# A sort split three and one, weights loaded once at the start, and loops written out

## The edit

The first load block is gone. One block now loads what sublayer 0 needs first, in pieces (q weights, batch 0 of x transposed, k, v, identity, then the rest), then the weights of nine later sublayers into buffers of their own, while the sort runs; the constant casts on GpSimd and the small preparations move into the same block. Only the masks of sublayer 7 are still loaded in it, beside its projections. The sort goes over three batches and then one; its first six steps run batch by batch. Threshold comparison, subtraction and addition of all row operations are VectorE's, woven between steps of the second sort. In the local layers the loops of TensorE, ScalarE, VectorE, GpSimd and the DMA queue are written out.

```diff
+EARLY = ("context_0", "grouped", "causal", "remembered", "fixed", "differential", "context_2", "limited", "linear")
+def place_early(nc, g, stack, io):
+    copies, homes = {}, {}
+    g.early = {}
+    def place(stage, name, shape, source, dtype=F32):
+        sbuf = room(nc, homes[EARLY.index(stage) + 1])
+        g.early[stage, name] = buffer = sbuf(f"early_{stage}_{name}", shape, dtype)
+        copies.setdefault(stage, []).append((buffer[:, :] if len(shape) == 2 else buffer[:, :, :], source))
...
+    place("linear", "qkv", [P, 3 * D], io["L3_attn_Wqkv"])
+    place("linear", "proj", [P, D], io["L3_attn_Wproj"])
+    place("linear", "columns", [P, 5], io["L3_attn_columns"])
+    place("linear", "same_head", [P, P], io["c_same_head"])
...
+    for n in "qkvo":
+        place("context_0", n, [P, D], io[f"L0_xattn_w_{n}"])
+    place("context_0", "keep", [1, B * CTX], io["mask_BxS2_if1"].rearrange("b s -> (b s)").unsqueeze(0), I32)
+    return [copy for stage in EARLY for copy in copies[stage]], homes
...
-            @block.sync
-            def _(sp):
-                for dst, src in copies:
-                    sp.dma_start(dst, src).then_inc(s["loaded"], 16)
-                sp.wait_ge(s["loaded"], 16 * len(copies))
+            if copies:
+                @block.sync
+                def _(sp):
+                    for dst, src in copies:
+                        sp.dma_start(dst, src).then_inc(s["loaded"], 16)
+                    sp.wait_ge(s["loaded"], 16 * len(copies))
...
-        load(nc, g, [(w[n][:, :], io[f"L2_xattn_W_{n}"]) for n in w] +
-             [(b_q[:, :], io["L2_xattn_b_q"].unsqueeze(1)), (b_k[:, :], io["L2_xattn_b_k"].unsqueeze(1)),
-              (b_v[:, :], io["L2_xattn_b_v"].unsqueeze(0)), (b_o[:, :], io["L2_xattn_b_o"].unsqueeze(0))] +
-             [(keep[i][:, :], io["mask_turned"][k0:k0 + kn, :]) for i, (k0, kn) in enumerate(KT_CTX)],
-             ones=(rows[:, :, :],), zeros=(mask[1][:, :],))
...
+        with nc.Block() as block:
+            @block.sync
+            def _(sp):
+                for i, (k0, kn) in enumerate(KT_CTX):
+                    sp.dma_start(keep[i][:, :], io["mask_turned"][k0:k0 + kn, :]).then_inc(fetched["keep_loaded"], 16)
...
+        project(nc, g, [Projection(w["q"], False, q_parts, b_q), Projection(w["k"], True, k_parts, b_k)],
+                Values(w["v"], True, rows, b_v))
...
+                    dve.wait_ge(fetched["keep_loaded"], 16 * len(KT_CTX))
...
+        clear(nc, fetched)
...
-    NC = len(RUNS) - 1
+def sort_order(first, count):
+    done = 0
+    for b in range(first, first + count):
+        for done, (run, apart) in enumerate(merging_steps(1, 4)):
+            yield run, apart, done, (b - first) * QT, QT
+    for run, apart in merging_steps(8, S // 2):
+        done += 1
+        yield run, apart, done, 0, count * QT
...
+    GROUPS = ((0, B - 1), (B - 1, 1))
+    LAST = len(GROUPS) - 1
+    SHORT, LONG = (2, 4), tuple(1 << i for i in range(3, S.bit_length() - 1))
+    ORDERS = [list(sort_order(*group)) for group in GROUPS]
...
-        turns = [sbuf(f"srt_{n}", [P, GT, S]) for n in "abc"]
-        ranked, sums, soft = (sbuf(f"srt_{n}", [P, GT, S]) for n in ("ranked", "sums", "soft"))
+        turns = [[sbuf(f"srt_{n}{i}", [P, count * QT, S]) for n in "ab"] for i, (_, count) in enumerate(GROUPS)]
...
-        def subtract_tau(engine, vec, n, t):
-            engine.wait_ge(s["tau_done"], n * GT + t + 1)
-            engine.wait_ge(s["shifted"], (n + 1) * GT)
-            vec.tensor_tensor(sums[:, t, :], scores_of(n)[:, t, :], sums[:, t, :],
-                              ALU.subtract).then_inc(s["diff_done"], 1)
-        def add_soft(engine, vec, n, t):
-            engine.wait_ge(s["clipped"], n * GT + t + 1)
-            engine.wait_ge(s["soft_scaled"], (n + 1) * GT)
-            vec.tensor_tensor(sums[:, t, :], sums[:, t, :], soft[:, t, :], ALU.add).then_inc(s["weights_done"], 1)
...
+                sp.dma_start(w["q"][:, :], io["L0_attn_Wq"]).then_inc(s["weights_loaded"], 16)
+                sp.dma_start(g.xT[:, 0:S], io["xT"][:, 0:S]).then_inc(s["xT_loaded0"], 16)
+                sp.dma_start(w["k"][:, :], io["L0_attn_Wk"]).then_inc(s["weights_loaded"], 16)
+                sp.dma_start(w["v"][:, :], io["L0_attn_Wv"]).then_inc(s["weights_loaded"], 16)
+                sp.dma_start(g.ident[:, :], io["c_ident"]).then_inc(s["weights_loaded"], 16)
+                for b in range(1, B):
+                    sp.dma_start(g.xT[:, b * S:(b + 1) * S], io["xT"][:, b * S:(b + 1) * S]
+                                 ).then_inc(s[f"xT_loaded{b}"], 16)
+                sp.dma_start(g.x[:, :, :], io["x"].rearrange("b (t p) d -> p (b t) d", p=P)).then_inc(s["x_loaded"], 16)
+                sp.dma_start(g.ctxT[:, :], io["ctxT"]).then_inc(g.early_loaded, 16)
+                for dst, source in copies:
+                    sp.dma_start(dst, source).then_inc(g.early_loaded, 16)
+                sp.wait_ge(g.early_loaded, 16 * (len(copies) + 1))
...
+                pe.wait_ge(s["columns_stored"], 1)
+                for b in range(B):
+                    back(b)
...
+                front_qk(0)
+                front_scores(0)
+                for b in range(B - 1):
+                    front_qk(b + 1)
+                    copy_ends(0, 2, b * QT, QT)
+                    front_scores(b + 1)
+                    copy_ends(0, 4, b * QT, QT)
+                for run in LONG:
+                    copy_ends(0, run)
...
+                copy_ends(1, 2)
+                act.wait_ge(s["max_done"], 1)
+                for b in range(B - 1):
+                    for m in batch_tiles(b):
+                        rank(m)
+                    copy_ends(1, 4 << b)
+                copy_ends(1, 32)
+                for b in range(B - 1):
+                    for m in batch_tiles(b):
+                        count_above(m)
+                    if b == 1:
+                        copy_ends(1, 64)
+                exps(0)
+                copy_ends(1, 128)
+                for b in range(1, B - 1):
+                    exps(b)
+                for b in range(B - 1):
+                    for m in batch_tiles(b):
+                        tau(m)
+                copy_ends(1, 256)
+                for b in range(B - 1):
+                    for m in batch_tiles(b):
+                        clip(m)
+                    if b:
+                        back(b - 1)
+                back(B - 2)
+                act.wait_ge(s["max_done"], 2)
+                b = B - 1
+                for m in batch_tiles(b):
+                    rank(m)
+                exps(b)
+                for m in batch_tiles(b):
+                    count_above(m)
+                for m in batch_tiles(b):
+                    tau(m)
+                for m in batch_tiles(b):
+                    clip(m)
+                back(b)
...
-                for n in range(NG):
-                    negate_max(n)
-                    if n + 1 < NG:
-                        above(n)
-                        tau_bias(n)
-                        for t in range(GT):
-                            subtract_tau(pool, nc.gpsimd, n, t)
-                        for t in range(GT):
-                            add_soft(pool, nc.gpsimd, n, t)
-                    else:
-                        above(n)
...
+                negate_max(0)
+                for b in range(B - 1):
+                    threshold_from(b)
+                for b in range(B - 1):
+                    tau_bias(b)
+                for b in range(B - 1):
+                    scale_from(b)
+                negate_max(1)
+                threshold_from(B - 1)
+                scale_from(B - 1)
+                tau_bias(B - 1)
...
+                def above(b):
+                    dve.wait_ge(s["threshold_done"], b + 1)
+                    for m in range(b * QT, (b + 1) * QT):
+                        nc.vector.tensor_scalar(ranked(m), ranked(m), threshold[:, m:m + 1], None,
+                                                ALU.is_gt).then_inc(s["above_done"], 1)
+                def subtract_tau(b):
+                    for m in range(b * QT, (b + 1) * QT):
+                        dve.wait_ge(s["tau_done"], m + 1)
+                        nc.vector.scalar_tensor_tensor(sums(m), scores[:, m, :], minus_max[:, m:m + 1], sums(m),
+                                                       ALU.add, ALU.subtract).then_inc(s["diff_done"], 1)
+                def add_soft(b):
+                    dve.wait_ge(s["scale_done"], b + 1)
+                    for m in range(b * QT, (b + 1) * QT):
+                        dve.wait_ge(s["clipped"], m + 1)
+                        nc.vector.scalar_tensor_tensor(sums(m), soft(m), soft_scale[:, m:m + 1], sums(m),
...
+                sort(0, {(4, 1, B - 2): find_flag, (32, 1, 0): store_flag})
+                sort(1, {(8, 1, 0): lambda: scans(0), (16, 4, 0): lambda: scans(1), (16, 1, 0): lambda: above(0),
```

(168 more changed lines are left out.)

428 lines of the change are left out of this document (178 added, 250 removed).

## The program it belongs to

```
def _sparsemax(x):                    # sublayer 0, on rows of 512 scores
    n = x.shape[-1]
    z = x - jnp.max(x, axis=-1, keepdims=True)
    step = (jnp.sum(z, axis=-1, keepdims=True) - 1.0) / n
    sorted_z = -jnp.sort(-z, axis=-1)
    cumsum_z = jnp.cumsum(sorted_z, axis=-1)
    is_gt = sorted_z > step
    k = jnp.max(rng * is_gt, axis=-1, keepdims=True)
    tau = (cumsum_z - 1.0 - step * k) / k
    return jnp.clip(z - tau, 0.0)
scores = (Q @ K.T) / sqrt(128)
attention = cond(mean(abs(x)) < 1, _sparsemax, softmax, scores)
return attention @ V

for i in range(6):                    # sublayer 11: heads 16, window 32
    x = attn_layer(shift_tokens(x), Wqkv[i], q_scale[i], k_scale[i], Wo[i]) + x
    x = ffn_layer(shift_tokens(x), ln_g[i], ln_b[i], W1[i], b1[i], W2[i], b2[i]) + x
```

## The kernel as it stood

| | before |
|---|---|
| median of 3 runs | 5388.47 us |
| the profiled execution's own time | 5394.93 us |
| its span | 5393.1 us |
| TensorE busy | 4122.7 us (76%) |
| VectorE busy | 3272.7 us (61%) |
| ScalarE busy | 2679.9 us (50%) |
| GpSimd busy | 1336.2 us (25%) |
| instruction fetches | 6.01 MB on one queue, 0.84 MB on another |
| sublayer 0, sort and row operations | 42.75 to 481.65 us |
| local layers | 3203 us to the end |

### One profiled run, no edit

One profiled execution on the slowest core, in us unless ns is written; L12 is line 12 of the kernel. 1 busy time (PEld: TensorE's weight loads), 2 busy tenths in 40 slices (PEclk: granted clock), 3 DMA queues, 4 the chain that ended last, 5 costly groups with the idle time before them and its releaser, 6 DMA issues. The chain is left out here.

```text
span 5393.1 us, 131203 instructions
## 1 busy us (share of the span) xinstructions
PE 4122.7 (76%) x45549; PEld 2416.3 (45%) x45678; DVE 3272.7 (61%) x5912; ACT 2679.9 (50%) x5510; POOL 1336.2 (25%) x2908
## 2 busy tenths in 40 slices
PE   2003767876669896786994679999999999999997
PEld 1002333433332221443441337666666667666765
DVE  7994444544447676435555337676766666666665
ACT  2124623544447575441222436565666566566664
POOL 0062200111101111110000234444444444343443
PEclk7556977988779898887995779999999999999998
DMA  1000020000000000003440000000000000000000
GB/s 33 0 0 3 2 63 28 1 4 1 10 27 1 1 1 1 13 6 101 135 132 4 3 23 28 5 10 23 5 27 5 9 23 5 10 23 6 27 5 11
DMA packets 60379, 110.36 MB, mean 20 GB/s; under 512 B 11351, under 2 KB 43203, under 8 KB 58604
## 3 DMA queue, kind: packets, MB, share of 16 engines
q1 hardware_dynamic: 59126, 101.70, 6.6%
q0 software_dynamic: 784, 1.80, 0.2%
HBM read 96.06 MB, written 1.74 MB: 18 GB/s over the span
## 5 line engine op out<-in xcount | busy, mean ns | idle before, releaser
L673 DVE TENSOR_REDUCE minus_max<-banks 128x1 f32<-128x512 f32 (+4 forms) x1152 | 606.1, 570 | 323.0 <-PE banks L568 316.1
L638 ACT ACTIVATE probs<-banks 128x512 f32<-128x512 f32 (+4 forms) x1152 | 581.0, 556 | 342.0 <-PE banks L606 339.6
L2768 POOL TENSOR_TENSOR loc_cos_part<-loc_cos_part,loc_sin_part 128x512 f32<-128x512 f32 x388 | 494.5, 1275 | 756.3 <-DVE loc_sin_part L3198 756.3
L2841 PE MATMUL banks<-loc_w_qkv,loc_shifted 128*128 (+1 forms) x1552 | 420.0, 417 | 90.9 <-issue 75.9
L2841 PEld LDWEIGHTS banks<-loc_w_qkv,loc_shifted 128*128 128x128 f32 x1552 | 298.3, 202 | 138.9 <-issue 78.3
L606 PE MATMUL banks<-q_stack,k_stack 64*128 64x512 bf16 (+3 forms) x1152 | 255.4, 383 | 101.0 <-DMA q_stack<-max_rows 73.1
L3195 DVE TENSOR_TENSOR loc_cos_part<-banks,loc_table 128x512 f32<-128x512 f32 x388 | 264.6, 682 | 87.1 <-ACT loc_square L3063 86.6
L3231 DVE TENSOR_TENSOR loc_headsT<-banks,loc_sum_inv 128x512 f32<-128x512 f32 x192 | 132.6, 690 | 300.4 <-ACT loc_sum_inv L3103 289.8
L3223 DVE TENSOR_REDUCE loc_minus_max<-banks 128x4 f32<-128x384 f32 x386 | 197.0, 552 | 177.1 <-PE banks L2908 176.4
L697 POOL CAST max_parts<-minus_max 128x8 bf16<-128x8 f32 x192 | 36.7, 191 | 1053.9 <-DVE minus_max L673 1053.9
L3063 ACT ACTIVATE loc_square<-banks 128x512 f32<-128x512 f32 x388 | 226.6, 590 | 142.7 <-PE banks L2841 142.7
(11 more groups left out here) (512 smaller groups left out, 9518.8 us busy)
## 6 DMA issues: line engine op xcount, KB each, us to landing
expert_share<-limited_rows SPq DMA_DIRECT2D x136, 256.0 KB, 4.0
expert_w<-in_L_ffn_pairs_dram SPq DMA_DIRECT2D x84, 192.0 KB, 2.4
loc_w_qkv<-in_L_ffn_Wqkv_dram SPq DMA_DIRECT2D x7, 1536.0 KB, 8.2
expert_share<-grouped_rows SPq DMA_DIRECT2D x32, 256.0 KB, 4.1
q_stack<-max_rows SPq DMA_DIRECT2D x384, 3.0 KB
loc_v_edge<-loc_v SPq DMA_DIRECT2D x192, 32.0 KB, 1.8
fixed_w<-in_L_ffn_experts_dram SPq DMA_DIRECT2D x8, 514.5 KB, 3.7
loc_pack<-in_L_ffn_pack_dram SPq DMA_DIRECT2D x6, 537.5 KB, 4.2
```

The lines of the kernel that those rows point to most:

```text
L638: nc.scalar.activation(probs[(a % 2) * C + k][e][0:kn, q0:S], t_bank[e][0:kn, q0:S], ACT.Exp, scale=scale).then_inc(s["exp_done"], 1)
L673: nc.vector.tensor_reduce(minus_max[:, u, e, qs[0]:qs[0] + len(qs)], view, AX.X, ALU.max, negate=True).then_inc(s["max_done"], 1)
L2768: nc.gpsimd.tensor_tensor(cos_part[:, tiles, :], cos_part[:, tiles, :], sin_part[:, tiles, :], ALU.add).then_inc(s["summed"], 1)
L2841: ins = nc.tensor.matmul(g.bank[3 * j][:, (t % 2) * QK:(t % 2 + 1) * QK], xs[:, t * P:(t + 1) * P], w_qkv[:, ds(at, QK)], start=True, stop ...
```

## A guess before measuring

Three stages, each with its own limit (TensorE in the local layers, VectorE in sublayer 0, loads starting the later sublayers), so gains add: -68 - 37 - 35 = -140, giving 5248 us, range 5215 to 5290.

## Timing with the edit

The kernel after takes 5213.63 us, the median of four runs. One of the four took 8201.29 us, for a reason that no record shows, and is left out of the ratio; the other three lie between 5211.14 and 5214.25 us. The kernel before took 5391.3 us, again the median of four runs.

What follows compares the result with a forecast made beforehand.

Steps and rivals of the forecast that it cites:

- The local layers: Loops there written out: TensorE's 75.9 us idle at jumps back vanishes, some returning as waits on VectorE; 68 us gained.
- The deduction: Local layers: part of TensorE's 75.9 us of removed pauses returns as waits on VectorE, so only 68 us count.
- The rival, late fetches of written-out code: Local layers: 192 head pairs each stall 1 us at late instruction fetches, about 5440 us; chance of slower 0.04.
- Sublayer 0: Bound by VectorE: earlier sort start -23, woven row operations and scans against unstretched steps, shorter tail -28; together -37 us.
- the sum: Sublayer 0's added VectorE row operations: 12 tiles, three operations each at 0.7 us or less, about 24 us.
- The early loads: Later sublayers begin with loads; the gain there is 2.5 us in the second, estimated at -35 us over nine sublayers.
- The estimate for the other eight: Later sublayers beyond the second: other load lists are longer, one holds masks; part of the -35 us for nine sublayers.

## Afterwards

### Why the prediction was right and wrong

**The main cause, outright.** The change made the kernel 178 us faster, and about 110 of them come from one loop: TensorE's, over 23 batches of the local layers. With that loop alone written out in the kernel before, the time was 5278.65 us against 5388.2; with it alone put back in the kernel after, 5323.73 us against 5213.63. Some 64 more came ahead of the local layers, by the two traces. TensorE bounds the local layers, and each of 22 jumps back left it idle for 3.4 us; behind 21 of them it then ran at a lower granted clock, for instance 0.57 in the 3.7 us behind a jump, with eight matmuls at 3.34 us in place of 1.99.

**The local layers: right in place and kind, too small in size; this is the step that failed.** The prediction took 75.9 us of idle time at the jumps (as 23 of 3.3 us; it is 22 jumps of 3.43 and one entry of 0.46), deducted 8 for pauses that would come back as waits on VectorE, and forecast 68. The stage gave 121. The term that was missing is the lost clock: the matmuls behind a pause became faster, which shows as busy time and not as idle time, 2002.45 us to 1961.78, 40.7 us, and the prediction put it at nothing without a reason. The deduction was wrong too: the waits at the jumps fell by 75.4 us and the pauses did not come back, for the two largest waits on VectorE fell as well, from 31.6 to 30.0 us (`loc_z`) and from 8.3 to 5.9 (`loc_sin_part`). The rest of the 121, some 5 us, is these 4 us and smaller waits; the loops of the other engines may have given them. The missing term could have been estimated from the trace before: its stretch from 3288.8 to 4000 us had a granted clock of 0.98 in place of 1.00, and 0.02 of the 2129 us of the stage is some 43 us. The Trainium skill says in "TensorE: Matmul & The Clock Gate", section "HAM oscillation — how this bites in real kernels", that in a kernel whose short bursts of matmuls each wait for a DMA every burst starts at half the clock. The waits here were no DMAs; behind them the traces agree for pauses of 9.4 us (all 23) and for the jumps of before (21 of 22), and for pauses of 2.9 us without a jump only in 12 of 23.

**That a pause lowers the clock without a jump, and a jump with a short pause does not,** was shown apart. With the code written out and a pause of 9.4 us put in by semaphore increments, the eight matmuls behind each took 3.75 us; with one of 2.9 us, 2.7 to 3.8 behind 12 of 23. With a loop over two batches a pass, whose jumps paused 1.2 to 1.7 us, they kept 1.99 us behind every one, at register addresses. Whether a jump adds anything beside its pause is not settled: pauses of 3.0 to 4.0 us at jumps were followed by slow matmuls 42 times of 44, oftener than the 2.9 us without one.

**Why a jump pauses at all.** "Runtime: NRT & Kernel Launch" of the Trainium skill, section "Instruction fetch mechanics", says that instructions are fetched ahead in order, and that a taken jump to a block that is not held has to wait for its fetch. No run here shows that wait itself; that it is the cause is argued, not shown. The runs fit it in that another placement of the same loop changed the pause from 3.2 us to 2.6, and in that the loop fetched 39 packets more than straight code. They give no formula: a body of twice the length had the shortest pause, 1.2 us.

**The rival, late fetches of written-out code: it did not happen, and the reason that was given holds.** The prediction named it as the strongest way to a slower kernel, at 1 us for each of 192 head pairs. TensorE's waits at "issue" ahead of the first matmuls of a batch are 0.5 us in all, the only other one in the local layers is 2.1 us in both kernels, VectorE's fell from 8.3 us to 0.7, and the two fetch queues moved 6.69 MB, less than the 6.85 of before. With TensorE's loop put back in the kernel after, its queue moved 6.01 MB in place of 5.37: the body of the loop was fetched again in each pass, as the prediction had it. Only with TensorE's loop alone written out in the kernel before do four waits of 0.8 us at "issue" turn up that neither kernel has; late fetches may be what they are, but no run shows it.

**Sublayer 0: right to 5 us.** Forecast -37, measured -32.9. The start came 19.9 us earlier (23 forecast; the DMA engines were busy for 0.94 of the first 22.84 us, which may have held up the first loads, but no run shows it). The sort with the work woven into it took 397.2 us in place of 381.0, 16.2 more (13.5 forecast). In the woven part the comparisons cost 0.42 us a tile, the subtractions and additions 0.68 each, less than the 0.7 of the sum; what the sum had not are three waits on ScalarE's copies of row ends in the first six steps, which now come batch by batch, together 5.8 us (0.50, 3.08 and 2.20). The tail behind the last step took 28.7 us in place of 57.9, 29.2 less (28 forecast): half the tiles, and the comparisons at 1.68 us for four on VectorE where GpSimd took 12.35 us for eight. That sum is read from the two traces; no run had the sort's change alone.

**The early loads: right to 5 us.** Forecast -35, and the ten sublayers between the first and the local layers gave 30.8, again by the two traces alone. In the second sublayer the use of the mask now follows the memsets directly, 2.27 us after the first of them, where 4.24 us lay between the same two instructions before: 2.0 us, where 2.5 were forecast. The estimate for the other eight was a guess without rows, and that it came close is in part luck.

### What to carry to other kernels

On an engine that bounds its stage, price a loop's jump from the idle time ahead of the first instruction of a pass, and on TensorE add what the matmuls behind it lose at the lower clock: read the granted clock in the few microseconds after the pause, and do not pass over a 0.98 for the stage, which stood for 40 us here. Writing the loop out takes both away; a body of two batches a pass took away all of the lost clock and all but 14.8 us of the pauses, with the loop kept. Loops of the engines beside it are worth little (some 4 us here for all of them, and at most 8.6). Straight code fetched no more than a long loop body did (6.69 MB against 6.85).

### What was not expected of the hardware

The pause at a jump is on average 3.2 us for one body, 2.6 us for the same body placed elsewhere and 1.4 us for a body of two batches, each within 0.6 us over all passes of its loop, in one trace each. The clock's fall behind a pause is not a matter of its length alone: it fell behind pauses of 9.4 us always, behind jumps of 3.0 to 4.0 us in 42 cases of 44, behind jumps of 2.3 to 2.8 us in 14 of 22, behind jumps of 1.2 to 1.7 us in none of 10, and behind pauses of 2.8 to 3.1 us without a jump in 12 of 23, there in strict turn over the first twenty. Holding TensorE's stream by 64 semaphore increments cost 9.4 us and by 22 of them 2.9, more than in proportion; why is open.
